# A decoder layer's feed-forward: the output product in three rounded parts, the expert sum shared by three engines

### What does this kernel compute?

```python
h = relu(x @ gate_w1.T + gate_b1)
g = (h @ gate_w2.T + gate_b2).mean(axis=1)              # (B, E), E = 8
mW1 = W1 + einsum('be,efh->bfh', g, TW1)                # F = 2048, H = 512
mb1 = b1 + g @ Tb1
mW2 = W2 + einsum('be,ehf->bhf', g, TW2)
mb2 = b2 + g @ Tb2
u = gelu(einsum('bsh,bfh->bsf', x, mW1) + mb1[:, None, :])   # tanh approximation
out = einsum('bsf,bhf->bsh', u, mW2) + mb2[:, None, :]
```

### What does the change do?

The output product's operands are split too: ACT copies the summed weights (256 columns) and the GELU output (2 x 512) to rounded high parts, POOL subtracts to get the low parts (that of the GELU output in place), and TensorE does three matmuls, high-high, high-low, low-high, for each float32 one. In the sum of experts, ACT scales the last two in place over all 768 columns, POOL adds them, and DVE's two chains take six experts and then that pair. The split buffers go from three to two, a load now waits for POOL's low part of the second weights, and the first low part is made before the biases.

```diff
@@ -1605,7 +1605,9 @@
     GPB = S // GT
     EARLY = len(early_in)
     RING = len(tw_s)
-    SPLIT = 3
+    SPLIT = 2
+    ALONE = E - 2
+    SUMS = ALONE + 1
     W1 = KT * P
     ex = ExitStack()
     with ex:
@@ -1613,16 +1615,19 @@
         bank = [ex.enter_context(nc.psum_tensor(f"f_bank{i}", [P, 512], F32)) for i in range(8)]
         gw2_s, gb2_s, b1_s, b2_s = gate
         hsum, g_s = small("f_hsum", KT), small("f_g", E)
-        hwide = place("f_hwide", 43776, [P, KT, P])
-        w_hi, w_lo = place("f_w_hi", 47104, [P, SPLIT, W1], F32R), place("f_w_lo", 48640, [P, SPLIT, W1], F32R)
-        w2 = place("f_w2", 50176, [P, SPLIT, W - W1])
-        u = [place("f_u0", 35840, [P, S]), place("f_u1", 50944, [P, S])]
+        hwide = place("f_hwide", 47104, [P, KT, P])
+        w_hi, w_lo = place("f_w_hi", 49152, [P, SPLIT, W1], F32R), place("f_w_lo", 50176, [P, SPLIT, W1], F32R)
+        w2_hi, w2_lo = place("f_w2_hi", 43776, [P, SPLIT, W - W1], F32R), place("f_w2_lo", 44288, [P, SPLIT, W - W1], F32R)
+        u = [place("f_u0", 35840, [P, S]), place("f_u1", 47104, [P, S])]
+        u_lo = [place("f_u_lo0", 35840, [P, S], F32R), place("f_u_lo1", 47104, [P, S], F32R)]
+        u_hi = [place("f_u_hi0", 48128, [P, S], F32R), place("f_u_hi1", 51200, [P, S], F32R)]
 
         tw_in = early_in + [sem(f"tw_in{r}") for r in range(EARLY, RING)]
         g_set, g_mm = sem("g_set"), sem("g_mm")
         b1_set, b2_set, sum1_set, sum2_set = sem("b1_set"), sem("b2_set"), sem("sum1_set"), sem("sum2_set")
         w_hi_set, w_set = sem("w_hi_set"), sem("w_set")
-        u_mm, u_set = sem("u_mm"), sem("u_set")
+        scaled_set, pair_set, w2_hi_set, w2_set = sem("scaled_set"), sem("pair_set"), sem("w2_hi_set"), sem("w2_set")
+        u_mm, u_set, u_hi_set, u_lo_set = sem("u_mm"), sem("u_set"), sem("u_hi_set"), sem("u_lo_set")
         o_mm, out_set = sem("o_mm"), sem("out_set")
         block = ex.enter_context(nc.Block())
 
@@ -1630,7 +1635,7 @@
         def _(sp):
             for f in range(EARLY, FT):
                 wait(sp, w_set, f - RING + 1)
-                wait(sp, sum2_set, E * (f - RING + 1))
+                wait(sp, w2_set, f - RING + 1)
                 sp.dma_start(tw_s[f % RING][:, :, :], tw[f]).then_inc(tw_in[f % RING], 16)
             for k in range(OT):
                 for h in range(GPB):
@@ -1649,18 +1654,21 @@
 
             def first_expert(f, e):
                 of = tw_s[f % RING][:, :, 0:W1]
-                wait(dve, sum1_set, E * f + e)
+                wait(dve, sum1_set, SUMS * f + e)
                 dve.scalar_tensor_tensor(out=of[:, 0, :], in0=of[:, e + 1, :], scalar=g_s[:, e:e + 1],
                                          in1=of[:, 0, :], op0=ALU.mult, op1=ALU.add).then_inc(sum1_set, 1)
 
             def second_expert(f, e):
                 of = tw_s[f % RING][:, :, W1:]
-                to = of[:, 0, :] if e < E - 1 else w2[:, f % SPLIT, :]
-                wait(dve, sum2_set, E * f + e)
-                if e == E - 1:
-                    wait(dve, o_mm, f - SPLIT + 1)
-                dve.scalar_tensor_tensor(out=to, in0=of[:, e + 1, :], scalar=g_s[:, e:e + 1],
+                wait(dve, sum2_set, SUMS * f + e)
+                dve.scalar_tensor_tensor(out=of[:, 0, :], in0=of[:, e + 1, :], scalar=g_s[:, e:e + 1],
                                          in1=of[:, 0, :], op0=ALU.mult, op1=ALU.add).then_inc(sum2_set, 1)
+
+            def paired(f, columns, done):
+                of = tw_s[f % RING][:, :, columns]
+                dve.wait_ge(pair_set, f + 1)
+                dve.wait_ge(done, SUMS * f + ALONE)
+                dve.tensor_tensor(of[:, 0, :], of[:, 0, :], of[:, E - 1, :], ALU.add).then_inc(done, 1)
 
             def weights_lo(f):
                 dve.wait_ge(w_hi_set, f + 1)
@@ -1678,16 +1686,20 @@
             for f in range(FT + 1):
                 if f < FT:
                     dve.wait_ge(tw_in[f % RING], 16 * (f // RING) + 16)
-                for e in range(E):
+                for e in range(ALONE):
                     if e == 2 and f > 1:
                         weights_lo(f - 1)
                     if f < FT:
                         first_expert(f, e)
                     if f:
                         second_expert(f - 1, e)
+                if f < FT:
+                    paired(f, slice(0, W1), sum1_set)
+                if f:
+                    paired(f - 1, slice(W1, W), sum2_set)
                 if f == 0:
+                    weights_lo(0)
                     biases(b1_s, b1_set)
-                    weights_lo(0)
                 if f == 1:
                     biases(b2_s, b2_set)
             dve.wait_ge(b2_set, E)
@@ -1698,24 +1710,67 @@
                     dve.scalar_tensor_tensor(out=part, in0=bank[k * GPB + h][:, :], scalar=b2_s[:, 0, k:k + 1],
                                              in1=part, op0=ALU.add, op1=ALU.add).then_inc(out_set, 1)
 
+        @block.gpsimd
+        def _(pool):
+            def pairs(f):
+                pool.wait_ge(scaled_set, 2 * f + 2)
+                pool.tensor_tensor(tw_s[f % RING][:, E - 1, :], tw_s[f % RING][:, E - 1, :], tw_s[f % RING][:, E, :],
+                                   ALU.add).then_inc(pair_set, 1)
+
+            def second_lo(f):
+                pool.wait_ge(w2_hi_set, f + 1)
+                pool.tensor_tensor(w2_lo[:, f % SPLIT, :], tw_s[f % RING][:, 0, W1:], w2_hi[:, f % SPLIT, :].bitcast(F32),
+                                   ALU.subtract).then_inc(w2_set, 1)
+
+            pairs(0)
+            pairs(1)
+            for f in range(FT):
+                if f + 2 < FT:
+                    pairs(f + 2)
+                second_lo(f)
+                for h in range(GPB):
+                    n = slice(h * GT, (h + 1) * GT)
+                    pool.wait_ge(u_hi_set, GPB * f + h + 1)
+                    pool.tensor_tensor(u_lo[f % 2][:, n], u[f % 2][:, n], u_hi[f % 2][:, n].bitcast(F32), ALU.subtract
+                                       ).then_inc(u_lo_set, 1)
+
         @block.scalar
         def _(act):
             def weights_hi(f):
-                act.wait_ge(sum1_set, E * (f + 1))
+                act.wait_ge(sum1_set, SUMS * (f + 1))
                 wait(act, u_mm, GPB * (f - SPLIT + 1))
                 act.activation(w_hi[:, f % SPLIT, :], tw_s[f % RING][:, 0, 0:W1], ACT.Copy).then_inc(w_hi_set, 1)
 
+            def second_hi(f):
+                act.wait_ge(sum2_set, SUMS * (f + 1))
+                wait(act, o_mm, f - SPLIT + 1)
+                act.activation(w2_hi[:, f % SPLIT, :], tw_s[f % RING][:, 0, W1:], ACT.Copy).then_inc(w2_hi_set, 1)
+
+            def scaled(f):
+                act.wait_ge(tw_in[f % RING], 16 * (f // RING) + 16)
+                for e in (E - 2, E - 1):
+                    of = tw_s[f % RING][:, e + 1, :]
+                    act.activation(of, of, ACT.Copy, scale=g_s[:, e:e + 1]).then_inc(scaled_set, 1)
+
+            act.wait_ge(g_set, 3)
+            scaled(0)
+            scaled(1)
             weights_hi(0)
             act.wait_ge(b1_set, E)
             for f in range(FT):
+                if f + 2 < FT:
+                    scaled(f + 2)
                 if f + 1 < FT:
                     weights_hi(f + 1)
+                second_hi(f)
                 wait(act, o_mm, f - 1)
                 for h in range(GPB):
                     n = slice(h * GT, (h + 1) * GT)
                     act.wait_ge(u_mm, GPB * f + h + 1)
                     act.activation(u[f % 2][:, n], bank[4 + GPB * (f % 2) + h][:, :], ACT.Gelu_apprx_tanh,
                                    bias=b1_s[:, 0, f:f + 1]).then_inc(u_set, 1)
+                    act.wait_ge(u_set, GPB * f + h + 1)
+                    act.activation(u_hi[f % 2][:, n], u[f % 2][:, n], ACT.Copy).then_inc(u_hi_set, 1)
 
         @block.tensor
         def _(pe):
@@ -1733,12 +1788,14 @@
                     i.then_inc(u_mm, 1)
 
             def output(f):
-                pe.wait_ge(u_set, GPB * (f + 1))
-                pe.wait_ge(sum2_set, E * (f + 1))
+                pe.wait_ge(u_lo_set, GPB * (f + 1))
+                pe.wait_ge(w2_set, f + 1)
                 for k in range(OT):
                     for h in range(GPB):
-                        i = pe.matmul(bank[k * GPB + h][:, :], w2[:, f % SPLIT, k * P:(k + 1) * P],
-                                      u[f % 2][:, h * GT:(h + 1) * GT], start=f == 0, stop=f == FT - 1)
+                        for n, (wp, up) in enumerate(PARTS):
+                            i = pe.matmul(bank[k * GPB + h][:, :], (w2_hi, w2_lo)[wp][:, f % SPLIT, k * P:(k + 1) * P],
+                                          (u_hi, u_lo)[up][f % 2][:, h * GT:(h + 1) * GT],
+                                          start=f == 0 and n == 0, stop=f == FT - 1 and n == 2)
                 i.then_inc(o_mm, 1)
 
             pe.wait_ge(g_set, 2)
```

### What does the profiler show before the change?

How to read it: one execution, slowest core, us unless ns; L and a number is a source line. 1 busy time by engine, 2 the same in 40 slices (tenths; PEclk the granted TensorE clock), 3 DMA queues, 4 the chain that set the end, 5 groups by cost and what they waited for, 6 DMA issues and landing times. The chain is left out here.

```text
span 967.0 us, 15732 instructions; the slowest of 8 cores (949.3 to 967.0 us)
## 1 busy us (share of the span) xinstructions
PE 870.3 (90%) x6228; PEld 541.3 (56%) x6228; DVE 603.9 (62%) x1012; ACT 327.9 (34%) x600; POOL 311.6 (32%) x194
## 2 busy tenths in 40 slices
PE   3999999678888888999999999999898848999997
PEld 3777888555555543544444444444446745666664
DVE  6423300588888844436557777777657269999881
ACT  2232222233334320300356655666651212121121
POOL 3122220445545512310355766867860000000000
PEclk9989899689999998989989999999999778888899
DMA  8111100820000005670630601303006459999801
GB/s 202 54 44 44 44 1 1 247 83 24 24 24 24 25 34 146 178 212 17 175 92 1 132 2 38 90 1 132 2 1 239 203 217 333 344 344 347 321 1 43
DMA packets 30600, 108.47 MB, mean 112 GB/s; under 512 B 7616, under 2 KB 8000, under 8 KB 28480
## 3 DMA queue, kind: packets, MB, share of 16 engines
q1 hardware_dynamic: 30528, 107.47, 35.0%
HBM read 95.53 MB, written 11.67 MB: 111 GB/s over the span
## 5 line engine op out<-in xcount | busy, mean ns | idle before, releaser
L1131 DVE TENSOR_REDUCE c_neg_max<-c_ps_max 128x1 f32<-128x1024 f32 x128 | 150.2, 1216 | 62.2 <-PE c_ps_max L1447 61.4
L1361 ACT ACTIVATE c_pt<-c_ps_s 128x512 f32<-128x512 f32 x256 | 139.2, 596 | 91.1 <-PE c_ps_s L1422 80.6
L1071 POOL TENSOR_TENSOR c_pt_pair<-c_pt 128x2048 f32<-128x2048 f32 x31 | 148.8, 4809 | 41.2 <-ACT c_pt L1361 41.2
L1422 PE MATMUL c_ps_s<-c_qs,c_ks 100*128 100x512 f32 x256 | 95.0, 444 | 4.2 <-ACT c_pt L1361 4.2
L1653 DVE SCALAR_TENSOR_TENSOR tw<-tw,f_g 128x512 f32<-128x512 f32 x128 | 95.0, 742 | 0.3
L1422 PEld LDWEIGHTS c_ps_s<-c_qs,c_ks 100*128 100x128 f32 x256 | 44.3, 192 | 73.0 <-ACT c_pt L1361 56.6
L1447 PE MATMUL c_ps_max<-c_ks,c_qs 98*128 98x512 f32 x256 | 76.0, 418 | 9.6 <-DVE c_max_lo L1139 5.6
L296 PE MATMUL t_bank<-t_xnt_hi,t_w_hi 128*128 128x512 f32 x192 | 78.2, 407 | 3.6 <-DVE kq L242 2.1
L296 PE MATMUL t_bank<-t_xnt_lo,t_w_hi 128*128 128x512 f32 x192 | 77.6, 404 | 0.0
L296 PE MATMUL t_bank<-t_xnt_hi,t_w_lo 128*128 128x512 f32 x192 | 77.6, 404 | 0.0
L1730 PE MATMUL f_bank<-xnt_hi,f_w_hi 128*128 128x512 f32 x128 | 62.1, 485 | 14.2 <-DVE f_w_lo L1667 14.2
(11 more groups left out here) (221 smaller groups left out, 1486.2 us busy)
## 6 DMA issues: line engine op xcount, KB each, us to landing
tw<-in_tw SPq DMA_DIRECT2D x16, 3456.0 KB, 17.4
t_stage<-in_wqkv SPq DMA_DIRECT2D x12, 512.0 KB, 3.7
c_ks<-k_hi SPq DMA_DIRECT2D x8, 512.0 KB, 7.4
c_qs<-q_hi SPq DMA_DIRECT2D x16, 256.0 KB, 4.9
t_xin<-in_x SPq DMA_DIRECT2D x4, 512.0 KB, 7.7
a_xs<-in_x SPq DMA_DIRECT2D x8, 256.0 KB, 2.6
a_wo_s<-in_wo SPq DMA_DIRECT2D x8, 256.0 KB, 7.0
ahead<-in_ctx_t SPq DMA_DIRECT2D x1, 2048.0 KB, 13.8
```

Of the source, the lines that this page charges most:

```text
L1071: pool.tensor_tensor(pt_pair[:, n % 2, :, :], pt[:, (i - 1) % 4, :, :], pt[:, i % 4, :, :], ALU.add).then_inc(pair_set, 1)
L1131: dve.tensor_reduce(neg_max[:, g % 2, u:u + 1], ps_max[u % 2][:, :, :].rearrange("p t n -> p (t n)"), AX.X, ALU.max, negate=True).then_inc ...
L1361: act.activation(pt[:, i % 4, h, :], ps_s[h % 2][:, :], ACT.Exp, scale=SCALE).then_inc(exp_set, 1)
L1422: pe.matmul(ps_s[h % 2][:, :], ks[t % KSLOTS][0:ROWS, h, kb * P:(kb + 1) * P], qs[t % QSLOTS][0:ROWS, h, half * QH:(half + 1) * QH], start ...
```

### How long did it take before?

| what | value |
|---|---|
| median of 3 runs | 961.21 us (960.33 to 985.64) |
| profiled execution, slowest core (core 2) | span 967.0 us |
| die 0, die 1 (medians of their cores) | 960.7 us, 953.5 us |
| PE, DVE, ACT, POOL busy over the span | 90%, 62%, 34%, 32% |
| the feed-forward | from about 782 us to the end |

### What happened to the run time?

Change in run time: +3.0%.

The changed kernel took 991.29 us (989.97 to 992.77) against 962.21 us for the kernel before beside it: ratio 1.0301, 95% interval 1.0286 to 1.0316, slower by 29 us.

What follows compares the result with a forecast made beforehand. TensorE was taken to bound the feed-forward at 10.50 us a block, transfers close behind. The output product saves 15 us, the start perhaps 2 us, load delays and lower clock cost a few: 14 us net, 947 us (940 to 958).

Steps and rivals of the forecast that it cites:

- TensorE sets the pace: Feed-forward: TensorE bounds a block at 10.50 us; the output product in three parts saves 1.05 us, at full clock 0.70 us.
- DVE loses two experts in each chain, gains two plain sums, and keeps its lead: Sum of experts in the feed-forward: DVE, busy 17.31 us in 20 before, should stay ahead of TensorE.
- POOL's 4.8 us a block hide: Feed-forward helpers: POOL gets 768 + 256 + 2 x 512 columns, about 4.8 us, which should hide.
- The strongest way to slower: Feed-forward: ACT waits for block f + 2, POOL may slow DVE; 11.8 us blocks, about 981 us; slower by over 2% 0.07.
- The start gives 2 us: Start of the feed-forward: six experts before the first product make it shorter, which may give 2 us more.
- The blocks that lie ready let TensorE run ahead of the transfers: Feed-forward loads: transfers can't go faster, but waiting blocks let TensorE run ahead; output product saves 15 us in all.
- the rise of the clock at the end of the loads: Feed-forward: TensorE needs 10.50 us a block at the lower mean clock, 8.88 us once full; about 11 and 5 blocks.

### Why was the prediction wrong?

The forecast was 947 us (940 to 958), a gain of 14 us; the measured time was 991.29 us against 962.21, a loss of 29.

**Main cause.** POOL's new instructions read their inputs from SBUF, and a DVE instruction with both inputs in SBUF stands still while one of them does. In the changed kernel a DVE update of 512 columns took 2.32 us beside POOL's addition of 768 columns and 0.74 us with POOL at rest; four such stretches cost DVE 4.15 us a block. Its block went from 9.1 us, hidden behind TensorE's 10.50 us, to 12.06 us (7.9 us of its own work and those 4.15), and it set the pace. Before, TensorE's 14 steps from the second block to the last took (948.80 - 806.03) / 14 = 10.20 us each, a mean over stretches at a granted clock of 0.81 and of 1.00; 14 x (12.06 - 10.20) = 26 us of the 29. The proof is in two additions to the kernel before. POOL additions on spare memory, for which nothing waits, took it from 946.80 to 994.74 us; fills on the same memory, at the same moments, left it at 986.32 us beside 986.23, on a chip that grants TensorE less clock, and left DVE's update at 741 ns where the additions made it 969 ns. And the two halves of the change add up: with POOL making the output product's low parts and DVE summing all eight experts DVE lost 2.5 us a block, with the new sum alone in the kernel before 1.6 us, together the 4.1 us.

This is what the Trainium skill, page "SBUF — State Buffer", section "Who interferes with whom", states: "A DVE instruction with two SBUF inputs contends with a GpSimd instruction that reads SBUF, not with one that only writes it". The runs agree in both halves, 969 ns for the mean update beside the additions and 741 ns beside the fills.

Step by step:

- *TensorE sets the pace, and the three parts take 3.15 us at the lower clock, 2.73 us at the full one, where float32 took 4.20 and 3.43.* The price was right: 2.72 us for 12 matmuls at full clock. But it was a saving on an engine that no longer ended last; TensorE's busy time fell from 20.00 to 15.82 us in a window of 20 and nothing was gained.
- *DVE loses two experts in each chain, gains two plain sums, and keeps its lead.* **This step failed.** DVE's own work did fall, from 9.1 to 7.9 us a block, but the block took DVE 12.06 us, and its lead over TensorE was gone. The step counted DVE's instructions at the durations that they have with POOL idle, and the trace before has no POOL work in the feed-forward to show another.
- *POOL's 4.8 us a block hide, since 4.8 is less than 9.5.* POOL was busy for 0.94 + 2.78 + 2.13 = 5.85 us, and hidden in its own queue, but not in DVE's. This belongs to the same error: the forecast asked whether POOL has the time, and not whether it can read SBUF while DVE does.
- *The strongest way to slower: ACT waits for block f + 2 to land before it rounds the weights, and POOL slows DVE; 11.8 us a block, 981 us, chance 0.07.* Its second half was the cause. The size came near (12.06 us), but by luck: the prediction has no working for the 11.8 us. Its first half played no part: with POOL cut to 16 columns and ACT's waits kept, the kernel took 943.52 us against 946.80. The chance was far too small for a thing of which the trace before held a sign.
- *The start gives 2 us.* POOL's first two additions fall into DVE's first updates, and two of these take 2.20 and 2.18 us instead of 0.76, so 2.9 us go in the first six updates.
- *The blocks that lie ready let TensorE run ahead of the transfers, to save 15 us.* Too large at full clock. With POOL's load gone the gain was 3.3 us, and from a load issued at 821.74 us on the chain was one of loads, at 349 GB/s or 10.1 us a block. The chip of that run grants the full clock; on one that grants 0.81 here TensorE would need 9.45 us a block and use up the ready blocks more slowly, so more of the 15 us may be left. This was not run there.

The trace before did hold the warning, in an earlier stage. The view is DVE and POOL in the timeline of the kernel before:

```profile
71.09 1.20 DVE L208 TENSOR_REDUCE t_gate_sum<-t_gates 64x16 f32<-64x1024 f32 x1
72.32 2.62 DVE L210 TENSOR_TENSOR t_gate_rows<-t_gate_sum,t_ident 64x1024 f32<-64x1024 f32 x1
74.88 0.67 DVE L242 SCALAR_TENSOR_TENSOR kq<-kq,t_bank 128x512 f32<-128x512 f32 x1
```

```profile
71.48 2.39 POOL L168 TENSOR_TENSOR t_w_lo<-t_stage,t_w_hi 128x1024 fp32r<-128x1024 f32 x1 [10.21 <-ACT t_w_hi L251]
```

The reduction, with one input, overlaps POOL's subtraction at no visible cost. The product at 72.32 us has two inputs in SBUF and 1,024 columns, for which the 512-column operations suggest about 1.3 us (an estimate, twice 0.66); it took 2.62 us, and POOL was done at 73.87 us, 1.07 us before it. It falls beside that subtraction in every trace and never alone, so it is a sign and no proof. In the same trace DVE's reductions from PSUM kept to 1.17 to 1.23 us whether a POOL addition of 4.6 us ran beside them or not.

### What carries over to other kernels?

Before work goes to POOL, look at the inputs of what DVE does at that moment. If DVE's instructions take both inputs from SBUF and POOL's read SBUF, count most of POOL's time as DVE's: in the changed kernel 4.15 us of POOL's 5.85 us a block. Here the three low parts of a block cost DVE 1.5 us done by itself and 2.5 us done by POOL. Work for POOL was free beside DVE instructions with one SBUF input (the other in PSUM), and where POOL only wrote. Of the first, the trace before has this pair, in which DVE keeps to its usual 0.69 us:

```profile
82.39 2.40 POOL L168 TENSOR_TENSOR t_w_lo<-t_stage,t_w_hi 128x1024 fp32r<-128x1024 f32 x1 [8.52 <-ACT t_w_hi L251]
```

```profile
84.11 0.69 DVE L242 SCALAR_TENSOR_TENSOR kq<-kq,t_bank 128x512 f32<-128x512 f32 x1 [2.03 <-ACT kq L279]
```

Before an engine's saving is counted in full, see which of the others is next: here DVE and the transfers were each within 1.5 us a block of TensorE.

### What else the runs showed of the hardware

- The two engines block each other, either way round: POOL's 512-column addition on spare memory took 1.04 us with DVE idle and 1.69 us on average in a row beside DVE's updates. The Trainium skill, page "SBUF — State Buffer", section "🔬 SBUF: two separate sides", calls the shared pair of ports "an exclusive lock, not a bandwidth split"; the stretched update of 2.32 us agrees: POOL's addition ended at 854.76 us and the update at 855.32 us, so that 0.56 us of it, most of its usual 0.74 us, came after.
- A long POOL instruction in the trace need not be one that holds DVE. With the sum of eight put back on DVE, POOL's low part of 256 columns, which takes 0.74 us beside an idle DVE (at 974.07 us in the changed kernel), took 2.66 us, and for the first 2 us of that DVE went on at full speed: POOL was the one that waited, over several DVE instructions and not only one. The first to be stretched is the update at 847.61 us, which ended 0.56 us after POOL. Why POOL got in just there is not shown.

```profile
845.62 2.66 POOL L1718 TENSOR_TENSOR f_w_lo<-tw,f_w_hi 128x256 fp32r<-128x256 f32 x1 [5.83 <-ACT f_w_hi L1739]
```

```profile
845.95 0.74 DVE L1658 SCALAR_TENSOR_TENSOR tw<-tw,f_g 128x512 f32<-128x512 f32 x1
846.61 0.47 DVE L1664 SCALAR_TENSOR_TENSOR tw<-tw,f_g 128x256 f32<-128x256 f32 x1
847.00 0.68 DVE L1675 TENSOR_TENSOR f_w_lo<-tw,f_w_hi 128x512 fp32r<-128x512 f32 x1
847.61 1.23 DVE L1658 SCALAR_TENSOR_TENSOR tw<-tw,f_g 128x512 f32<-128x512 f32 x1
```

- The granted TensorE clock in the same stretch differed by chip, at the same matmuls and with the transfers at a share of 1.00: 0.81 in the steady part of the kernel before; 0.81 from 840 to 960 us in the kernel with the fills, also after the transfers had ended; 1.00 from 820 to 900 us in the kernel with the new sum alone, with TensorE busy for 19.1 us or more in every 20. So the rise of the clock at the end of the loads, which the forecast took from one trace (0.81 to 1.00 at about 915 us), is not tied to the loads alone; on the chip of the fills, in the kernel in which DVE makes all low parts and POOL has no work, it did rise, from 0.81 to 0.95 from 940 to 960 us, when they were over. What sets it stays open.
- With POOL's instructions cut to 16 columns, ACT's scaling of 768 columns in place and the full transfers left DVE at 743 ns an update: only POOL had held it.
